# A selective scan with states across the partitions: 16 states by 8 channels, with B, C and delta replicated by DMA

**Trace summary.** The page is one execution under the profiler, slowest core; times in us unless marked ns, Lnnn a source line. Parts: engine busy times, 40 slices in busy tenths (PEclk is TensorE's granted clock), DMA queues, the critical chain, the costliest instruction groups (busy, mean ns, idle before and its releaser), DMA issues.

```text
span 2616.4 us, 22383 instructions
## 1 busy us (share of the span) xinstructions
PE 1910.8 (73%) x7084; PEld 847.4 (32%) x7084; DVE 2256.6 (86%) x1652; ACT 1492.2 (57%) x1950; POOL 1345.5 (51%) x614
## 2 busy tenths in 40 slices
PE   4576777687776787777876876868777678778764
PEld 2232223242332423333332422324233242224242
DVE  2599999999899988999999898898889998999812
ACT  3584547566475655655565654856547565457513
POOL 0558554943467434763549435484346843554310
PEclk9598888897898887888888878879779888889865
DMA  1000000000000000000000000000000000000000
GB/s 68 17 0 1 0 1 17 0 1 1 21 1 0 1 6 17 0 1 1 5 16 1 1 0 6 17 1 1 1 5 1 0 1 5 1 0 1 5 1 4
DMA packets 17397, 14.44 MB, mean 6 GB/s; under 512 B 8816, under 2 KB 17008, under 8 KB 17136
## 3 DMA queue, kind: packets, MB, share of 16 engines
q1 hardware_dynamic: 17264, 12.84, 1.6%
HBM read 10.71 MB, written 2.13 MB: 5 GB/s over the span
## 4 chain that ended last, share of the span: by engine, by line
DVE 36%; issue 29%; PE 19%; ACT 10%; POOL 5%; DVEq 1%; DMA 0%; POOLq 0%; SPq 0%; ACTq 0%
PE ps L925 19%; DVE xs L914 16%; DVE xs L903 8%; DVE q L909 3%; ACT a L632 2%; POOL z L428 2%; POOL room L379 2%; DVE room L703 1%; DVE room L778 1%; ACT m L636 1%; ACT L459 1%; ACT ln_r L461 1%; ACT room L539 1%; DVE room L861 1%; DVE room L871 1%
## 5 line engine op out<-in xcount | busy, mean ns | idle before, releaser
L428 POOL TENSOR_TENSOR z<-q,xs 128x1024 f32<-128x1024 f32 x384 | 944.8, 2461 | 966.5 <-DVE xs L914 799.4
L914 DVE TENSOR_TENSOR_SCAN xs<-a,xs 128x1024 f32<-128x1024 f32 x384 | 1047.3, 2727 | 0.2
L925 PE MATMUL ps<-z,half_ident 128*128 128x512 f32 x1536 | 897.6, 703 | 13.2 <-POOL z L428 13.2
L925 PE MATMUL ps<-stack,sel 96*128 96x512 bf16 (+1 forms) x2304 | 526.6, 354 | 299.3 <-DVE xs L903 207.9
L903 DVE TENSOR_TENSOR xs<-ps,du 128x1024 f32<-128x1024 f32 x384 | 462.5, 1204 | 86.8 <-PE ps L925 81.0
L636 ACT ACTIVATE m<-dsum,eps_col,Ahalf 128x1024 f32<-128x1024 f32 x384 | 472.2, 1230 | 0.6
L909 DVE SCALAR_TENSOR_TENSOR q<-m,ps 128x1024 f32<-128x1024 f32 x384 | 463.4, 1207 | 0.3
L632 ACT ACTIVATE a<-delta,Aneg 128x1008 f32<-128x1008 f32 x384 | 430.6, 1121 | 0.1
L925 PEld LDWEIGHTS ps<-z,half_ident 128*128 128x128 f32 x1536 | 326.2, 222 | 282.4 <-issue 221.1
L615 ACT ACTIVATE x_end<-xs 128x16 f32<-128x16 f32 x384 | 86.1, 224 | 562.9 <-DVE xs L914 562.3
L925 PEld LDWEIGHTS ps<-stack,sel 96*128 96x128 bf16 x2304 | 150.3, 103 | 717.2 <-DVE xs L903 349.0
(11 more groups left out here) (152 smaller groups left out, 1528.8 us busy)
## 6 DMA issues: line engine op xcount, KB each, us to landing
xin<-x_dram SPq DMA_DIRECT2D x16, 512.0 KB, 4.5
out_dram<-outT SPq DMA_DIRECT2D x16, 130.0 KB
pack<-packed_dram SPq DMA_DIRECT2D x1, 1276.5 KB, 6.0
room<-packed_dram SPq DMA_DIRECT2D x1, 992.0 KB, 7.9
```

Source lines behind the costliest of these rows:

```text
L428: pool.tensor_tensor(z[:, p, :], q[:, p, :], xs[:, p, :], ALU.mult).then_inc(s["z_done"], 1)
L914: dve.tensor_tensor_scan(xs[:, px, :], a[:, p, :, :].rearrange("p e l -> p (e l)"), xs[:, px, :], 0.0, ALU.mult, ALU.add).then_inc(s["x_do ...
L925: return pe.matmul(o, lhsT, rhs, start=start, stop=stop, skip_group_check=True)
```

**Timings so far.**

| what | before |
|---|---|
| time, median of 3 runs (lowest to highest) | 2616.25 us (2609.59 to 2626.66) |
| span of the profiled execution | 2616.4 us |
| VectorE busy | 2256.6 us (86%) |
| TensorE matmuls busy | 1910.8 us (73%) |
| ScalarE busy | 1492.2 us (57%) |
| GpSimd busy | 1345.5 us (51%) |
| DMA | 14.44 MB in 17397 packets |
| chain that ended last, by engine | VectorE 36%, issue 29%, TensorE 19%, ScalarE 10%, GpSimd 5% |
| VectorE busy from 60 to 120 us | 26.27 of 60 us |
| VectorE busy from 120 to 180 us | 53.06 of 60 us |
| VectorE busy from 2500 to 2560 us | 5.77 of 60 us |
| granted TensorE clock, stretches of 60 us from 900 to 1320 us | 0.73 to 0.93 |

**Reference program.**

```python
x_dbl = xc @ w_xproj
dt, Bm, Cm = (x_dbl[..., :DTR], x_dbl[..., DTR:DTR + DST], x_dbl[..., DTR + DST:])
delta = jax.nn.softplus(dt @ w_dt + b_dt)
...
dA = jnp.einsum('bld,dn->bldn', delta, A)
dB_u = jnp.einsum('bld,bld,bln->bldn', delta, u, Bm)
shifted = jnp.pad(dA[:, 1:], ((0, 0), (1, 1), (0, 0), (0, 0)))[:, 1:]
dA_cumsum = jnp.exp(jnp.cumsum(shifted[:, ::-1], axis=1))[:, ::-1]
xs = jnp.cumsum(dB_u * dA_cumsum, axis=1) / (dA_cumsum + 1e-12)
y = jnp.einsum('bldn,bln->bld', xs, Cm)
return y + u * D
```

**Modification.** The partitions of a step's tile now hold 16 states by 8 channels, so that a step covers 16 states of 8 channels; there are still 48 steps to a block (16 groups of channels, 3 groups of states). The tables B and C are written to DRAM and read back replicated, once for each block; delta and its running sum go the same way, for each group of channels, every third step. TensorE puts delta u of a group into PSUM once for three steps. VectorE multiplies it by B from PSUM into PSUM, and scans from there into SBUF. q is gone: GpSimd forms w = x C and then m w, and TensorE adds both up, folding the 16 states of a channel in the same matmul. In 6 of the 48 steps VectorE forms (m + 1) x C itself, and TensorE adds up once. The sum of the four input features, formerly four VectorE operations, is now done in the transposing matmuls. The splitting of B and C into bf16 pieces is gone, and the turns of the side work are other ones.

The diff, cut to the step loops, the loads and the matrices (the turns, the tail stages and the allocations are left out):

```diff
+            def tile_loads(b, p, g):
+                k = g % 2
+                sp.dma_start(delta_t[:, k, :], delta_d[p, g * DR:(g + 1) * DR, :].unsqueeze(0)
+                             .to_broadcast([GR, DR, T])).then_inc(s[f"delta_in{k}"], 16)
+                sp.dma_start(dsum_t[:, k, :], dsum_d[p, g * DR:(g + 1) * DR, :].unsqueeze(0)
+                             .to_broadcast([GR, DR, T])).then_inc(s[f"dsum_in{k}"], 16)
+            def bc_load(p, k):
+                g, first = k // 2, k % 2 * DST
+                to = (Bt, Ct)[k % 2]
+                sp.dma_start(to[:, p, g, :], bc_d[p, first + g * GR:first + (g + 1) * GR, :].unsqueeze(1)
+                             .to_broadcast([GR, DR, T])).then_inc(s["bc_in"], 16)
+            def iteration(i, ip, pre, post):
+                for g in range(ND):
+                    if g == 0:
+                        if pre:
+                            if post:
+                                sp.wait_ge(s["outT_ready"], i)
+                            sp.wait_ge(s["scratch_set"], (i + 1) * SCR)
+                            sp.wait_ge(s["delta_kept"], i * 2 + 2)
+                            load(i + 1)
+                    if pre and 8 <= g < 14:
+                        if g == 8:
+                            sp.wait_ge(s["scratch_set"], (i + 2) * SCR)
+                            if post:
+                                sp.wait_ge(s["tail_z"], i)
+                                sp.wait_ge(s["tail_dBu"], i)
+                        bc_load(1 - ip, g - 8)
+                    if g + 2 < ND or pre:
+                        sp.wait_ge(s["a_ready"], i * DST + 3 * g + 3)
+                        sp.wait_ge(s["m_ready"], i * DST + 3 * g + 3)
+                        if g + 2 < ND:
+                            tile_loads(i, ip, g + 2)
+                        else:
+                            tile_loads(i + 1, 1 - ip, g + 2 - ND)
+                if post:
+                    store(i - 1)
...
             def iteration(i, ip, pre, post):
                 for n in range(DST):
-                    N, p = i * DST + n, n % NX
-                    pool.wait_ge(s["x_done"], N + 1 + NBUF)
-                    pool.wait_ge(s["q_done"], N + 1 + NBUF)
-                    pool.wait_ge(s["y_added"], N + 1)
-                    pool.tensor_tensor(z[:, p, :], q[:, p, :], xs[:, p, :], ALU.mult).then_inc(s["z_done"], 1)
-                    for k in range(3):
-                        side_work_at(3 * n + k, -4, work, i, ip, pre, post)
+                    N, p = i * DST + n, n % 2
+                    if on_pool(n):
+                        pool.wait_ge(s["x_done"], N + 1)
+                        at_least(pool, "w_added", N - n + same_slot(n) + 1)
+                        at_least(pool, "z_done", pool_count(i, same_slot(n)))
+                        pool.tensor_tensor(img(wz[:, p, :], GRID), img(xs[:, p, :], GRID), head(Ct[:, ip, n % NG, :]),
+                                           ALU.mult).then_inc(s["w_done"], 1)
+                    side_work_at(3 * n, work, i, ip, pre, post)
+                    side_work_at(3 * n + 1, work, i, ip, pre, post)
+                    if on_pool(n):
+                        pool.wait_ge(s["m_ready"], N + 1)
+                        pool.wait_ge(s["w_done"], pool_count(i, n))
+                        pool.tensor_tensor(m[:, n % 3, :], m[:, n % 3, :], wz[:, p, :], ALU.mult)\
+                            .then_inc(s["z_done"], 1)
+                    side_work_at(3 * n + 2, work, i, ip, pre, post)
...
+            def bc_keep(b, p):
+                act.wait_ge(s["bc_copied"], (b + 1) * NR)
+                act.dma_start(bc_d[p], bc).then_inc(s["scratch_set"], 16)
+            def d_keep(b, p):
+                act.wait_ge(s["soft_step"], b * 6 + 6)
+                act.dma_start(delta_d[p], delta[:, 0:T]).then_inc(s["scratch_set"], 16)
+                act.wait_ge(s["dsum_ready"], b + 1)
+                act.dma_start(dsum_d[p], dsum[:, :]).then_inc(s["scratch_set"], 16)
...
                 for n in range(DST):
-                    N, p = i * DST + n, n % 2
-                    side_work_at(3 * n, 4, work, i, ip, pre, post)
-                    act.wait_ge(s["x_done"], N + 1)
+                    N, g = i * DST + n, n // 3
+                    side_work_at(3 * n, work, i, ip, pre, post)
+                    if n % 3 == 0:
+                        act.wait_ge(s[f"delta_in{g % 2}"], i * (ND // 2 * 16) + (g // 2 + 1) * 16)
+                    at_least(act, "x_done", N - 1)
                     if n >= 2:
-                        keep_end(N - 2, n - 2, ip)
-                    elif not first:
-                        keep_end(N - 2, DST + n - 2, 1 - ip)
-                    act.activation(a[:, p, :, 1:GRID], dv[:, :, 1:GRID], ACT.Exp, scale=Aneg[:, n:n + 1])\
-                        .then_inc(s["a_ready"], 1)
-                    side_work_at(3 * n + 1, 4, work, i, ip, pre, post)
-                    act.wait_ge(s["q_done"], N + 1)
-                    act.activation(m[:, p, :].rearrange("p (e l) -> p e l", l=GRID), head(dsum[:, ip, :]), ACT.Tanh,
+                        keep_end(n - 2, ip)
+                    elif post:
+                        keep_end(DST + n - 2, 1 - ip)
+                    act.activation(a[:, n % 2, :, 1:GRID], img(delta_t[:, g % 2, :])[:, :, 1:GRID], ACT.Exp,
+                                   scale=Aneg[:, n:n + 1]).then_inc(s["a_ready"], 1)
+                    side_work_at(3 * n + 1, work, i, ip, pre, post)
+                    if n % 3 == 0:
+                        act.wait_ge(s[f"dsum_in{g % 2}"], i * (ND // 2 * 16) + (g // 2 + 1) * 16)
+                    if on_pool(n - 3):
+                        at_least(act, "z_added", pool_count(i, n - 3))
+                    else:
+                        at_least(act, "w_added", N - 2)
+                    act.activation(img(m[:, n % 3, :], GRID), head(dsum_t[:, g % 2, :]), ACT.Tanh,
                                    scale=Ahalf[:, n:n + 1], bias=eps_col[:, 3:4]).then_inc(s["m_ready"], 1)
-                    side_work_at(3 * n + 2, 4, work, i, ip, pre, post)
+                    side_work_at(3 * n + 2, work, i, ip, pre, post)
...
             def iteration(i, ip, pre, post):
-                dve.wait_ge(s["du_ready"], i * 2 + 2)
+                dve.wait_ge(s["bc_in"], (i + 1) * (2 * NG * 16))
                 for n in range(DST):
-                    N, p, px = i * DST + n, n % NBUF, n % NX
-                    dve.wait_ge(s["B_ready"], N + 1)
-                    dve.wait_ge(s["z_done"], N + 1)
-                    dve.wait_ge(s["x_kept"], N + 1)
-                    dve.tensor_tensor(xs[:, px, :].rearrange("p (e l) -> p e l", l=GRID),
-                                      psB.rearrange("p b (e l) -> p (b e) l", l=GRID), head(du[:, ip, :]), ALU.mult)\
+                    N, p = i * DST + n, n % 2
+                    if n % NG == 0:
+                        dve.wait_ge(s["du_set"], i * ND + n // NG + 1)
+                    if on_pool(n - 1):
+                        at_least(dve, "x_done", N)
+                    else:
+                        at_least(dve, "once_done", both_count(i, n - 1))
+                    dve.tensor_tensor(img(flat(psX), GRID), img(flat(psDU), GRID), head(Bt[:, ip, n % NG, :]), ALU.mult)\
                         .then_inc(s["dBu_done"], 1)
-                    side_work_at(3 * n, 0, work, i, ip, pre, post)
-                    dve.wait_ge(s["m_ready"], N + 1)
-                    dve.wait_ge(s["C_ready"], N + 1)
-                    dve.scalar_tensor_tensor(q[:, px, :], m[:, p, :], 1.0, psC.rearrange("p b c -> p (b c)"),
-                                             ALU.add, ALU.mult).then_inc(s["q_done"], 1)
-                    side_work_at(3 * n + 1, 0, work, i, ip, pre, post)
+                    side_work_at(3 * n, work, i, ip, pre, post)
+                    if on_pool(n):
+                        at_least(dve, "w_done", pool_count(i, same_slot(n)))
+                        at_least(dve, "x_kept", pool_count(i, same_slot(n)))
                     dve.wait_ge(s["a_ready"], N + 1)
                     dve.wait_ge(s["dBu_done"], N + 1)
-                    dve.tensor_tensor_scan(xs[:, px, :], a[:, p, :, :].rearrange("p e l -> p (e l)"), xs[:, px, :], 0.0,
-                                           ALU.mult, ALU.add).then_inc(s["x_done"], 1)
-                    side_work_at(3 * n + 2, 0, work, i, ip, pre, post)
+                    to = xs[:, p, :] if on_pool(n) else flat(psX)
+                    dve.tensor_tensor_scan(to, a[:, p, :, :].rearrange("p e l -> p (e l)"), flat(psX), 0.0, ALU.mult,
+                                           ALU.add).then_inc(s["x_done"], 1)
+                    side_work_at(3 * n + 1, work, i, ip, pre, post)
+                    if not on_pool(n):
+                        dve.wait_ge(s["x_done"], N + 1)
+                        dve.tensor_scalar(x_end[:, ip, n, :], flat(psX)[:, GRID - 1::GRID], 2.0, None, ALU.mult)\
```

(158 more changed lines are left out.)

343 lines of the change are left out of this document (148 added, 195 removed).

**Estimate beforehand.** The prediction took TensorE as the tightest engine, GpSimd and VectorE close behind: some 1,930 us among the steps, with waits 2,080 us, plus 220 us for start and end, 2,300 us; range 2180 to 2450 us.

**Outcome.** Change in run time: +4.5%.

The changed kernel took 2741.99 us (median of 4 runs, 2737.78 to 2745.93), beside 2621.45 us for the kernel before (median of 4, one run more than in the table of before): a ratio of 1.045 (95% interval 1.039 to 1.051). It is 4.5% slower; 2300 us had been forecast.

A forecast was written before the change was run, and what follows sets the result against it.

The forecast's parts named there:

- VectorE (about 1,750 us, scan about 2.28 us): VectorE's whole need after q is dropped (463 us), some 115 us paid back and the scan shortened (another 170 us off).
- The reading that VectorE and GpSimd had been in each other's way: Scan's 2727 ns against 2.28 us with GpSimd idle: both engines reading SBUF only; one input in PSUM ends it.
- the prediction's strongest way to the other side: Scan still collides with a nearly always busy GpSimd, takes over 3.2 us and slows GpSimd too: about 2,700 us.
- GpSimd (about 1,850 us): GpSimd's total: two products in 336 steps, 672 times some 2.4 us, 1,610 us, plus what is left of side work.
- The DMA hidden: New DMA traffic should hide, since loads are asked for about three steps ahead; no time was added.
- TensorE (about 2,000 us, 1,930 of them among the steps): TensorE's total as tightest engine: 1,540 us of additions with delta u, plus 460 us of other matmuls.
- start and end: Time outside the steps, put at 220 us on top of 2,080 us for the steps.
- Additions and delta u: On TensorE, 106 additions of two halves in a block, 1.82 us each at full clock: 1,540 us.
- All other matmuls: TensorE's work besides additions and delta u, put at 460 us, some of it outside the steps.
- The prediction named the clock only as a way to be wrong: TensorE's granted clock staying near 0.85 would alone give some 2,430 us.
- With waits among three nearly full engines I take 2,080 us for the steps: All steps together: TensorE tightest at some 1,930 us, GpSimd and VectorE close behind, with waits 2,080 us.

**Why the prediction was wrong.**

**The direction, and the main cause.** The forecast was 2300 us, 12% faster; the kernel took 2741.99 us and became 4.5% slower, by 122 us between the profiled spans. The direction was decided by a cost that the forecast had not priced: the sum over the 48 states of each image's last token. Before the change VectorE did it, in 11.6 us. Now TensorE folds it with 48 float32 matmuls of 16 columns in a block, 17.5 to 20.6 us in each of 8 blocks and 150.4 us in all, and VectorE waits 142.7 us for the result. With 45 of these 48 matmuls left out the kernel took 2587.67 us, 154 us less, and was 1.1% faster than the kernel before, which still does that sum. So this part alone turns a small gain into the loss; the additions of w, for which the forecast had a price, cost about as much, 148 us. With the sum over w cut to 16 columns as well, one addition a step as before, it took 2459.8 us, 0.936 of before. The slowdown is shown to be work that the change put on TensorE. This part, the tail, is 154 of the 442 us that the forecast was off; where the rest lies is said under TensorE.

**VectorE (about 1,750 us, scan about 2.28 us): right.** It was busy 1725.5 us and the scan took 2285 ns, 2727 before. The reading that VectorE and GpSimd had been in each other's way is borne out. Before the change the 149 scans with GpSimd idle beside them took 2.28 us on average, and the 98 that had more than 1.5 us of GpSimd's work beside them took 3.76 us; in the changed kernel 259 scans have that much beside them and take 2.29 us, none over 2.30 us. The other side shows it too: the same GpSimd operation of the softplus takes 1292 ns now and took 2157 ns before (groups of GpSimd, of the kernel before and then of the changed one):

```profile
L354 POOL TENSOR_TENSOR room<-room 128x520 f32<-128x520 f32 x16 | 34.5, 2157 | 0.7
```

```profile
L427 POOL TENSOR_TENSOR room<-room 128x520 f32<-128x520 f32 x16 | 20.7, 1292 | 0.2
```

The Trainium skill, page "SBUF — State Buffer", section "Who interferes with whom", says that a VectorE instruction with two SBUF inputs contends with a GpSimd instruction that reads SBUF and that one with a single SBUF input, outside the two-port modes, does not; the trace agrees, by these numbers. So the prediction's strongest way to the other side, a scan that still collides and takes over 3.2 us, did not happen: that its 2,700 us lie near the measured time is chance.

**GpSimd (about 1,850 us): a little too high,** 1689.3 us. With its second product halved the time fell by only 59 us, so it was not the limit. **The DMA hidden: right.** VectorE waited for the replicated tables once, 29.1 us, and DMA is 1% of the chain.

**TensorE (about 2,000 us, 1,930 of them among the steps): the step that failed,** a term that was mis-sized. The forecast was a sum: 1,930 us of TensorE's work and 150 us of waits make 2,080 us for the steps, and 220 us for start and end make 2,300 us. The stretch of the steps in the changed kernel (columns: us, busy us and count of PE, PEld, DVE, ACT and POOL, granted clock, DMA share, GB/s):

```profile
109.00:2587.00 2478.00, 2246.65 (x7074) 1102.88 (x7075) 1686.79 (x1295) 1353.93 (x1686) 1663.71 (x776) 0.90 0.29 71
```

TensorE was busy for 2,247 us of it, the rest is 231 us, and start and end took 261 us. Of the 439 us between the forecast and the profiled span, 317 us are TensorE's work, 81 us are waits and 41 us are start and end. Two parts make up the 317 us. Additions and delta u were put at 1,540 us at full clock and took 1,754 us in this stretch; at its granted clock of 0.90 the 1,540 us make 1,711 us. The tail, for which there was no term, took 130 us in it. All other matmuls took about 363 us, 27 us less than the forecast had for them. The prediction named the clock only as a way to be wrong, though the kernel before had stretches of 0.73 to 0.93; its price for that way, some 2,430 us, holds no waits: 1,540 us at 0.85 are 272 us more, on 2,300 us some 2,570 us.

**"With waits among three nearly full engines I take 2,080 us for the steps": too little by 81 us, and by a reckoning that fails.** It compares the totals of the engines and adds some slack, as if work could be shifted between steps. The runs show that different steps wait for different engines. The shortest steps go at VectorE's pace, 3.66 us: with 587 us of w's additions left out, the 11 steps of at most 4 us kept their length, 40.9 and 41.5 us in a block, and when VectorE formed its own product in 24 steps instead of 6, those of them without side work took 6.47 us and the kernel 2906.94 us, 165 us more, though VectorE was idle for 29% of the span. The longest steps go at TensorE's pace: it is busy for 93% of the ten longest, and for 17.00 of 17.00 us in the tail and 15.00 of 15.00 us in another, while VectorE works for less than 4 us. In a block the ten longest steps came to 92.9 us before and come to 125.4 us now, most of them at other places, and the other 38 gained only 16 us. So leaving out the 587 us gave only 148 us: the shortest steps gave nothing, and TensorE's clock fell, from 0.877 to 0.794, with which the same additions of m w took 912.3 us instead of 774.8 us. How much each of the two kept back was not separated.

**What stays open.** Without w's additions and the tail the kernel is at 2459.8 us, still above the forecast, and its ten longest steps make up 102 of 285 us in a block. How much of these is TensorE's own work, how much the order of the side work's stages and how much the lower clock was not separated: with two bf16 matmuls of 512 columns in place of each addition of w the clock stayed at 0.804, so no run held it up. The transposing matmuls that now sum the input features, 60.2 us in all where 8.9 us were before, stand in one of the three longest steps and were not cut alone. For the steps between the shortest and the ten longest, about half of a block, no run shows which engine sets the pace; TensorE is busy for 90% of them and VectorE for 76%.

**What to carry to other kernels.**

Before moving a product or a sum to an engine, write down each engine's time step by step, side work included, and add up the slowest of each step. Here, with buffers that reach two or three steps ahead, that sum, with busy times from the trace, is 313.6 of the 326.1 us of a block, and 291.1 of 303.7 us with w's additions left out; TensorE's total is 294.7 and 249.8 us. Price a stage that is moved "for free" from the rows: 48 matmuls of 16 columns in a block, 189 ns for each of their 96 records, decided the sign here. A gain read at full TensorE clock holds only as long as the clock does: what is taken off TensorE lowered it in one run (0.877 to 0.794) and raised it in another (to 0.898).

**What the runs showed of the hardware.**

- Small float32 matmuls get cheaper by far less than their columns: 96 records of 16 columns took 18.16 us, 189 ns each, with the weight loads busy for all of it and a granted clock of 0.56. The 4 records of 512 columns behind them took 3.76 us at a granted clock of 0.50, 940 ns each: five times as much for 32 times the columns. At a granted clock of 1.00 four such records took 1.98 us, 495 ns each. In bf16, 768 records of 16 columns took 25.6 us before, 33 ns each. The Trainium skill, page "TensorE: Matmul & The Clock Gate", sections "LDWEIGHTS (loading the stationary operand)" and "Weight-path perf modes — Fast Weight Load (FWL) and DoubleRow", says that the load goes by the weight's columns and that the fast load is not used for FP32; the trace agrees in direction: float32 loads of 128 columns took 198 ns on average with 32 rows (delta u) and 200 ns with 128 rows (m), bf16 loads of 128 columns and 96 rows 103 ns in the kernel before.
- The granted clock fell to 0.56 in a stretch in which TensorE was busy for 17.00 of 17.00 us, with 16-column matmuls, and the addition behind it took 3.76 us instead of 1.98 us. All eight tails show such a fall, to between 0.50 and 0.60. One wholly at the lower level took 20.64 us and one at 0.60 took 17.53 us; by these two an estimate for the upper level is 11 us. Less work on TensorE did not move the mean clock in one direction: 0.877, then 0.794 without w's additions and 0.898 without the tail's.
- With the replicated loads the kernel moved 188.44 MB instead of 14.44 MB; these loads are 520 KB each, with a median of 4.7 to 8.0 us to landing, and DMA is 1% of the chain that ended last.
